# Selecting rows of small embedding tables: a far-off matmul and a maximum in place of masks and sums

**Profiler page.** One profiled execution on the slowest core, in us unless ns is written; L12 is line 12 of the kernel. 1 busy time (PEld: TensorE's weight loads), 2 busy tenths in 40 slices (PEclk: granted clock), 3 DMA queues, 4 the chain that ended last, 5 costly groups with the idle time before them and its releaser, 6 DMA issues.

```text
span 83.6 us, 1552 instructions; the slowest of 8 cores (81.9 to 83.6 us)
## 1 busy us (share of the span) xinstructions
PE 75.9 (91%) x597; PEld 67.1 (80%) x597; DVE 36.3 (43%) x84; ACT 30.4 (36%) x60; POOL 39.5 (47%) x58
## 2 busy tenths in 40 slices
PE   4999997079998999999999999999999799999980
PEld 1365992079677999999899989999997699999950
DVE  1583279584409808912880495079216120000010
ACT  3200060326325046742792476367415720001420
POOL 3498999899988998899899200000000000000000
PEclk9999999965579999999999999999999999999999
DMA  0789985182173128210399400000000000000000
GB/s 13 117 162 261 258 174 110 9 275 24 4 223 100 8 20 292 24 12 3 78 305 365 107 15 0 0 0 4 0 0 8 0 0 0 0 0 0 8 0 0
DMA packets 2313, 6.22 MB, mean 74 GB/s; under 512 B 1003, under 2 KB 1148, under 8 KB 2178
## 3 DMA queue, kind: packets, MB, share of 16 engines
q1 hardware_dynamic: 1446, 5.87, 24.9%
q0 software_dynamic: 832, 0.24, 4.1%
q10 hardware_dynamic: 28, 0.01, 0.0%
HBM read 6.09 MB, written 0.00 MB: 73 GB/s over the span
## 4 chain that ended last, share of the span: by engine, by line
PE 72%; DMA 9%; POOL 7%; ACT 3%; issue 3%; DVE 2%; DVEq 0%
PE b_l L553 31%; PE b_l L583 11%; PE b_g L566 7%; DMA xg<-in_table,idx 7%; POOL xg L294 6%; PE b_arr L538 5%; PE b_arr L472 3%; PE b_x L530 2%; DMA misc<-in_misc 2%; PE b_x L529 2%; PE b_g L503 2%; PE b_g L593 2%; PE b_l L503 1%; ACT g_sb L437 1%; PE b_x L544 1%
## 5 line engine op out<-in xcount | busy, mean ns | idle before, releaser
L294 POOL DMA_INDIRECT xg<-in_table,idx x26 | 32.2, 1239 | 6.4 <-issue 4.5
L553 PE MATMUL b_l<-w,prod 117*128 117x128 f32 (+1 forms) x224 | 30.8, 281 | 0.3 <-DVE prod L368 0.3
L553 PEld LDWEIGHTS b_l<-w,prod 117*128 117x128 f32 (+1 forms) x224 | 27.6, 191 | 1.5 <-issue 1.2
L368 DVE TENSOR_TENSOR prod<-arr,b_arr 117x384 f32<-117x384 f32 (+3 forms) x42 | 19.6, 504 | 20.8 <-ACT arr L425 18.2
L437 ACT ACTIVATE g_sb<-b_g 128x480 f32<-128x480 f32 (+1 forms) x11 | 9.8, 985 | 3.9 <-PE b_g L566 3.9
L425 ACT ACTIVATE arr<-b_arr 117x384 f32<-117x384 f32 (+1 forms) x18 | 7.8, 454 | 8.2 <-PE b_arr L538 7.5
L538 PE MATMUL b_arr<-x_parts,sels 128*117 128x384 f32 (+1 forms) x30 | 9.7, 385 | 0.0
L583 PE MATMUL b_l<-g_sb,w 128*128 128x128 f32 x78 | 9.0, 276 | 0.0
L583 PEld LDWEIGHTS b_l<-g_sb,w 128*128 128x128 f32 x78 | 8.8, 192 | 0.1
L472 PE MATMUL b_x<-warm 128*128 128x512 bf16 x12 | 5.5, 630 | 1.2 <-DVE warm L300 1.2
L566 PE MATMUL b_g<-xd,h_t 64*128 64x160 f32 x64 | 6.0, 315 | 0.6 <-ACT h_t L432 0.4
(11 more groups left out here) (78 smaller groups left out, 71.9 us busy)
## 6 DMA issues: line engine op xcount, KB each, us to landing
w<-in_w SPq DMA_DIRECT2D x3, 640.0 KB
wt<-in_wt SPq DMA_DIRECT2D x1, 1026.0 KB
w_raw<-in_w SPq DMA_DIRECT2D x1, 819.0 KB
w<-in_w SPq DMA_DIRECT2D x1, 576.0 KB
small<-in_small SPq DMA_DIRECT2D x1, 544.0 KB, 7.9
small<-in_small SPq DMA_DIRECT2D x1, 480.0 KB, 6.0
xg<-in_table,idx POOLq DMA_INDIRECT x26, 4.5
sels_raw<-in_sels SPq DMA_DIRECT2D x1, 298.2 KB, 8.4
```

The costliest lines, as they stand in the source:

```text
L294: pool.indirect_dma_start(xg[:, j, :], None, table, bass.IndirectOffsetOnAxis(ap=idx[0:KG, j:j + 1], axis=0)).then_inc(s_gather[p], 16)
L368: dve.tensor_tensor(prod[0:K, at % PROD_RING, 0:N], arr[p % 2][i][0:K, 0:N], b_arr[(ARRS * p + j) % BANKS][0:K, 0:N], ALU.mult).then_inc(s ...
L553: m = pe.matmul(b_l1[p % 2][:, g * H:(g + 1) * H], prod[0:K, at % PROD_RING, g * P:(g + 1) * P], w0[0:K, n * H:(n + 1) * H], start=(n == 0 ...
```

**Starting point.**

| what | value |
|---|---|
| median of 3 runs | 85.52 us (85.46 to 85.9) |
| the profiled execution: its own time | 85.47 us |
| its span on the slowest core (core 7; all cores 81.9 to 83.6) | 83.6 us |
| busy of the span: PE, PEld, DVE, ACT, POOL | 91%, 80%, 43%, 36%, 47% |
| granted TensorE clock, 7.58 to 13.00 us | 1.00 |
| granted TensorE clock, 17.20 to 21.70 us | 0.50 |
| granted TensorE clock, 21.70 to 25.50 us | 0.70 |
| granted TensorE clock from 25.50 us on | 1.00 |
| chain that ended last: PE, DMA, POOL, ACT | 72%, 9%, 7%, 3% |

**Reference program.**

```python
e = jnp.stack([tbl_f[ids[:, f]] for f in range(39)], axis=1)      # (1024, 39, 16)
x0 = h = e                                                        # two layers
for W in (W0, W1):                                                # (128, 39*39), (128, 39*128)
    h = jnp.einsum('bfd,bqd,hfq->bhd', x0, h, W.reshape(128, 39, -1))
    outs.append(h)
z = jnp.sum(jnp.concatenate(outs, axis=1), axis=2)                # (1024, 256)
h = relu(concatenate([z, dense_ctx], axis=1) @ W_top1 + b_top1)
y = relu(h @ W_top2 + b_top2) @ W_top3
```

**Patch.** The mask and the product with it are gone. The one-hot of the high part is made on VectorE in bf16, transposed by four matmuls, copied by ScalarE, and used as weights of a second matmul into the same PSUM columns: it takes 2^127 off every candidate row except the wanted one. VectorE then needs only a maximum over the candidates. The small tables are put in the opposite order (six of 8 candidates, then eight of 10), in six PSUM banks, no longer five; ScalarE and VectorE split the result bank by bank. The identity and the constants of the new matmul come in a DMA of their own, "early", on the ScalarE queue (416 columns of 2 bytes); the identity is no longer built on VectorE and no longer lies in sels, and low-id spreading waits for that DMA and works on 128 rows, not 14. The widening of sels moves from ScalarE to GpSimd, between the gathers of the first phase, which lose their spacers, and those of the second. Spare matmuls go from 6, 6, 6, 5 to 7, 6, 4, none. The sum that makes w0 and the first phase's low split move behind the copies of the small fields on VectorE.

```diff
-WARM = (6, 6, 6, 5)
+WARM = (7, 6, 4)
...
+        early = sb("early", [P, P + NFAR], U16)
+        ident_bf = early[:, 0:P].bitcast(BF16)
+        far = {nh: early[:, P + c:P + c + D * nh].bitcast(BF16) for nh, c in far_cols.items()}
...
-        hi_mask = sb("hi_mask", [P, SMALL, NHI])
+        hi_hot = sb("hi_hot", [P, 3 + 1, 4, 32], BF16)
+        hi_hot_t = sb("hi_hot_t", [P, 3 + 1, NB], BF16)
...
-            pool.memset(es[:, :, :], 0.0).then_inc(s_es0, 1)
-            pool.memset(es_parts[:, 0, :].bitcast(F32), 0.0).then_inc(s_es0, 1)
+            pool.memset(lo_bf[:, :], 0.0).then_inc(s_lo0, 1)
+            pool.memset(es_parts[:, :, :].bitcast(F32), 0.0).then_inc(s_es0, 1)
             pool.wait_ge(s_idx, 1)
             for p, (b0, nb, j0, jn) in enumerate(plan):
                 for j in range(j0, j0 + jn):
                     pool.indirect_dma_start(xg[:, j, :], None, table,
                                             bass.IndirectOffsetOnAxis(ap=idx[0:KG, j:j + 1], axis=0)).then_inc(s_gather[p], 16)
-                    pool.memset(spacer[:, j, :], 0.0)
+                    if p >= 1:
+                        pool.memset(spacer[:, j, :], 0.0)
+                if p == 0:
+                    pool.wait_ge(s_sel_in, 16)
+                    raw = sels_raw[:, :].bitcast(BF16)
+                    pool.tensor_copy(sels[:, 0:PICKS], raw[:, 0:PICKS]).then_inc(s_pick, 1)
+                    pool.tensor_copy(sels[:, PICKS:], raw[:, PICKS:]).then_inc(s_sel, 1)
...
-            dve.tensor_scalar(ident_bf[:, :], number[0:SMALL, :], row_no[0:SMALL, :], None, ALU.is_equal).then_inc(s_idbf, 1)
...
-            dve.tensor_tensor(hi_mask[:, :, :], hi_f[:, :].unsqueeze(2).broadcast_to([P, SMALL, NHI]),
-                              number[:, 0:NHI].unsqueeze(1).broadcast_to([P, SMALL, NHI]), ALU.is_equal).then_inc(s_hi, 1)
+            for k, (f, n, nh, c) in enumerate(banks):
+                block, r = hi_at(k)
+                dve.tensor_tensor(hi_hot[:, block:block + n, r, :], hi_f[:, f:f + n].unsqueeze(2).broadcast_to([P, n, 32]),
+                                  number.unsqueeze(1).broadcast_to([P, n, 32]), ALU.is_equal).then_inc(s_hi, 1)
...
-            def mask_rows(k):
+            def take_rows(k):
                 f, n, nh, c = banks[k]
                 dve.wait_ge(s_rows, k + 1)
-                if k == 0:
-                    dve.wait_ge(s_hi, 3)
-                dve.tensor_tensor(masked[k][:, :, :, :], b_small[k][:, 0:n * D * nh].rearrange("p (f d h) -> p f d h", d=D, h=nh),
-                                  hi_mask[:, f:f + n, 0:nh].unsqueeze(2).broadcast_to([P, n, D, nh]), ALU.mult).then_inc(s_masked, 1)
-            def sum_rows(k):
+                dve.tensor_reduce(es[:, :, f:f + n].rearrange("p d f -> p f d"),
+                                  b_small[k][:, 0:n * D * nh].rearrange("p (f d h) -> p f d h", d=D, h=nh), AX.X, ALU.max).then_inc(s_es, 1)
+            def small_low(k):
                 f, n, nh, c = banks[k]
-                dve.wait_ge(s_masked, k + 1)
-                if k == 0:
-                    dve.wait_ge(s_es0, 1)
-                dve.tensor_reduce(es[:, :, f:f + n].rearrange("p d f -> p f d"), masked[k][:, :, :, :], AX.X, ALU.add).then_inc(s_es, 1)
-            mask_rows(0)
+                dve.wait_ge(s_eshi, k + 1)
+                dve.tensor_tensor(es_parts[:, 1:, 32 + f:32 + f + n], es[:, :, f:f + n], es_parts[:, 1:, f:f + n].bitcast(F32),
+                                  ALU.subtract).then_inc(s_eslo, 1)
+            take_rows(0)
             for k in range(1, NSB):
-                mask_rows(k)
-                sum_rows(k - 1)
-            sum_rows(NSB - 1)
-            dve.wait_ge(s_eshi, 1)
-            dve.tensor_tensor(es_parts[:, 1:, 32:64], es[:, :, :], es_parts[:, 1:, 0:32].bitcast(F32), ALU.subtract).then_inc(s_eslo, 1)
+                take_rows(k)
+                small_low(k - 1)
+            small_low(NSB - 1)
...
-            split_low(0)
-            dve.wait_ge(s_w0, 16)
-            dve.tensor_tensor(w0[:, :], w0_raw[:, 0, :], w0_raw[:, 1, :], ALU.add).then_inc(s_w0r, 1)
...
             for k in (1, 3):
                 dve.wait_ge(s_str, k + 1)
                 dve.tensor_copy(*small_x(k)).then_inc(s_sxv, 1)
+                if k == 1:
+                    split_low(0)
+            dve.wait_ge(s_w0, 16)
+            dve.tensor_tensor(w0[:, :], w0_raw[:, 0, :], w0_raw[:, 1, :], ALU.add).then_inc(s_w0r, 1)
...
+            act.dma_start(early[:, :], early_in).then_inc(s_early, 16)
+            act.wait_ge(s_early, 16)
+            act.activation(ident[:, :], ident_bf, ACT.Copy).then_inc(s_idn, 1)
+            act.wait_ge(s_ht, 1)
+            act.activation(hi_hot_t[:, 0:3, :], b_hi[:, 0:3 * NB].rearrange("p (k b) -> p k b", b=NB), ACT.Copy).then_inc(s_htk, 1)
+            r = 32 * (NSB - 4)
+            act.activation(hi_hot_t[0:r, 3, :], b_hi[0:r, 3 * NB:4 * NB], ACT.Copy).then_inc(s_htk, 1)
...
+            act.wait_ge(s_es0, 1)
+            for k, (f, n, nh, c) in enumerate(banks):
+                act.wait_ge(s_es, k + 1)
+                act.activation(es_parts[:, 1:, f:f + n], es[:, :, f:f + n], ACT.Copy).then_inc(s_eshi, 1)
             split_high(0)
-            act.wait_ge(s_es, NSB)
-            act.activation(es_parts[:, 1:, 0:32], es[:, :, :], ACT.Copy).then_inc(s_eshi, 1)
...
+            def transpose_high():
+                pe.wait_ge(s_hi, 2 + NSB)
+                for k in range(3 + 1):
+                    r = 4 if k < 3 else NSB - 4
+                    hot = hi_hot[:, k, 0:r, :].rearrange("b r h -> b (r h)")
+                    m = pe.matmul(b_hi[0:32 * r, k * NB:(k + 1) * NB], hot, ident_bf, start=True, stop=True)
+                m.then_inc(s_ht, 1)
...
+                        to = b_small[k][:, i * w:(i + 1) * w]
+                        block, r = hi_at(k)
+                        r *= 32
+                        pe.matmul(to, onehot[:, f + i, :], small[:, c + i * w:c + (i + 1) * w], start=True, stop=False)
+                        m = pe.matmul(to, hi_hot_t[r:r + 32, block + i, :], far[nh][r:r + 32, :], start=False, stop=True)
...
             spare(WARM[0], b_x)
             spread_low_ids()
-            spare(WARM[1], b_x)
+            transpose_high()
+            spare(WARM[1], b_arr[0])
             look_up_small()
-            spare(WARM[2], b_l1[1])
+            spare(WARM[2], b_g[1])
             transpose_small()
+            pe.wait_ge(s_pick, 1)
             pick(0)
-            spare(WARM[3], b_arr[1])
             pe.wait_ge(s_sel, 1)
             pe.wait_ge(s_sxa, 2)
             pe.wait_ge(s_sxv, 2)
...
+    order = order[:BIG] + order[:BIG - 1:-1]
...
+    for nh, c in far_cols.items():
+        for r in range(0, P, 32):
+            far[r:r + nh, c:c + D * nh] = -FAR * (1 - _np.tile(_np.eye(nh, dtype=f32), (1, D)))
```

More of the change, by code:

```diff
@@ L42 @@
 W1_PIECES = 4
-WARM = (6, 6, 6, 5)
+WARM = (7, 6, 4)
 SPACE = 160
+FAR = 2.0 ** 127
 def pairs_of(nf):
@@ L76, in small_banks @@
         n = 1
-        while n < 3 and f + n < len(highs) and highs[f + n] == highs[f]:
-            n += 1
+        if highs[f:f + 3] == [highs[f]] * 3:
+            n = 3
         out.append((f, n, highs[f], col))
@@ L81, in small_banks, with far_columns, build @@
     return out, col
-def build(nc, misc_in, idf_in, table, small_in, sels_in, w0_in, w1_in, wt_in, wdense_in, out, highs, NF, D, M1, M2, ND):
+def far_columns(highs, D):
+    cols, c = {}, 0
+    for nh in sorted(set(highs)):
+        cols[nh] = c
+        c += D * nh
+    return cols, c
+def build(nc, misc_in, idf_in, early_in, table, small_in, sels_in, w0_in, w1_in, wt_in, wdense_in, out, highs, NF, D, M1, M2, ND):
     H = P
@@ L88, in build @@
     SMALL = NF - BIG
-    NHI = max(highs)
+    far_cols, NFAR = far_columns(highs, D)
     K1, K2 = M1 // P, M2 // P
@@ L109, in build @@
     assert K1 == BANKS + 1 and K2 == 2 and GROUP * D == P and NB == P and COLS <= 448 and GMAX * P <= 512 and GMAX * HALF_N <= 512
-    assert NSB == 5 and NBC == 4 and BIG <= 32 and SMALL <= 32 and KG <= P and D == 16
+    assert NSB == 6 and NBC == 4 and BIG <= 32 and SMALL <= 32 and KG <= P and D == 16
     W_T1, W_T2 = 2 * M1, K1 * M2
@@ L121, in sem @@
             return ctx.enter_context(nc.semaphore(name))
-        misc = sb("misc", [P, GATHERS + 1 + SMALL + 1 + SMALL + HALF_B], I32)
+        misc = sb("misc", [P, GATHERS + 1 + SMALL + 1 + 32 + HALF_B], I32)
         at = [0]
@@ L131, in build @@
         idx_raw, first_row, ids_b = part(GATHERS), part(1), part(SMALL)
-        row_no, number, mask = part(1).bitcast(F32), part(SMALL).bitcast(F32), part(HALF_B).bitcast(F32)
+        row_no, number, mask = part(1).bitcast(F32), part(32).bitcast(F32), part(HALF_B).bitcast(F32)
         ids_f = sb("ids_f", [SMALL, NB], I32)
@@ L135, in build @@
         lo_i = sb("lo_i", [SMALL, NB], I32)
-        lo_bf = sb("lo_bf", [SMALL, NB], BF16)
-        ident_bf = sb("ident_bf", [SMALL, SMALL], BF16)
```

(69 more changed lines are left out.)

**After the run.** The kernel now needs 5.7% more time.

The changed kernel takes 90.45 us (median; 89.9 to 91.42), the kernel before 85.71 us beside it: a ratio of 1.057, 95% interval 1.048 to 1.065, so about 4.8 us slower where 2.5 us faster was forecast.

The account below looks back on a forecast made before the run. TensorE runs almost without a gap from about 25 us, so prologue savings move the end if gathers keep up. Of 3.9 us at the first product, 2.2 to 2.8 pass, summed to up to 2.5: 83.0 us, 81.6 to 84.9.

Parts of the forecast that it names:

- The look-up was to start 1.2 us later: Prologue: with the early DMA and the high one-hot and its transposes added, the look-up starts 1.2 us later than 8.00.
- its rival: Prologue: early DMA lands 2 us late and the clock falls with no spares left; about 86.3 us, slower 0.10.
- was to add 1.5 us, 0.1 us per field: Look-up: with a second matmul per field it takes 1.5 us longer, to about 15.3 us.
- The clock was to hold: Transposes before phase 0: spares in a shorter gap mostly hold the clock; 16 transposes at full speed save some 1.5 us.
- not 1.7: Before phase 0: taking out the five spare matmuls that hold back the first phase saves up to 1.7 us.
- 3.9 us at the first product: End of the prologue: 0.7 us from earlier transposes, 1.5 from their speed and up to 1.7 from spares removed.
- Only 2.2 to 2.8 us were to get past the gathers: Later phases: with gathers 0.9 us late, only some 2.2 to 2.8 us of the gain can be passed on.
- its room of 2.1 and 1 us: Phase 3: rows in by 38.91, wanted by ScalarE at 40.98, 2.1 us of room; about 1 us more in queues.
- 0.9 for later gathers: GpSimd: the copies of sels outweigh the lost spacers, so later gathers come 0.9 us later.

**Why the prediction was wrong.**

The 4.8 us come from three costs that together outgrow a gain of about the size that was forecast: the constants of the new matmul land late, that matmul breaks up the look-up, and the clock is halved in the first phase. Undoing them one at a time took 2.55, 2.8 and 2.5 us off 90.3 us: loading the constants ahead of the tables (87.75 us), grouping the second matmuls (87.53 us), filling two gaps with spare matmuls, which work on zeros and only keep TensorE busy (87.8 us). With all three undone the kernel took 84.2 us (its two fastest executions of ten), and 85.7 before the change.

1. *The look-up was to start 1.2 us later.* It started 4.6 us later (12.61 us, before 8.00), and this step failed first. The spreading of the row numbers, which comes ahead of the look-up, had needed 7 KB and an identity made on VectorE; now it waits for a DMA of 106 KB, named early, issued at 1.42 us on another queue beside 1 MB of tables. It landed 6.4 us after its issue, at 7.85 us, and TensorE idled for 3.54 us. Issued ahead of the tables, on their queue, it landed at about 4.9 us, and the first product came 2.8 us sooner. The prediction named this DMA only in its rival, 2 us late; the spreading was 4.0 us late. The Trainium skill (DMA: Bandwidth & Descriptors, Queues, rings and completion order) says that each DMA engine takes turns, packet by packet, between the queue rows that have work. The trace agrees that a queue of its own gives no precedence; how the wait divides between turns and early's own short rows, no run here shows.

2. *The second matmul, one for each of 14 fields, was to add 1.5 us, 0.1 us per field.* It cost 0.32 us each: the look-up took 8.7 us, before 4.7, and 4.1 with the second matmul left out. The estimate had no row behind it, and it fits a matmul among its own kind: with three of a kind in a row a second matmul took 0.09 us, and three fields 1.15 us, no longer 1.74. What costs is alternation: a 128-row fp32 pair, then a 32-row bf16 matmul, and each weight load starts only with its own matmul. The Trainium skill (TensorEngine Tiling (Array Packing), Key Properties) says that changing the tiling mode drains TensorE. The trace agrees with a drain at each change; whether the rows or the type cause it was not tried.

3. *The clock was to hold, so the five spare matmuls before the first phase (phase 0) could go.* It held through the transposes (16 in 2.0 us, no longer 3.65), as forecast, but fell at about 26.6 us (0.60 granted from 26.30 to 28.00 us, 0.50 behind), after two gaps of 0.6 and 0.7 us in which TensorE waited for small copies. Phase 0 lost 2.6 us. With five spares in those gaps the clock stayed at 1.00 and the first twelve products took 1.58 us, no longer 2.89, from the same start. The five spares of before had stood in the way less than forecast: they held TensorE to 23.49 us, but the copy that phase 0 needs ended only at 22.41, so taking them out could save some 1.1 us, not 1.7; and behind them the clock was back at 1.00 (from 25.50 us). The prediction's rival, slower at 86.3 us with a chance of 0.10, had both the late DMA and this fall of the clock; the price of the second matmul was not in it.

4. *Behind the look-up time was to be saved: 3.9 us at the first product, or 6.6 without the 1.2 and 1.5 us of cost.* This was right. The transposes start 1.07 us behind the look-up, no longer 4.57, as VectorE's maxima and splits follow it bank by bank; and from the transposes to the first product it takes 5.7 us, no longer 8.3. That is 6.1 us.

5. *Only 2.2 to 2.8 us were to get past the gathers, the indirect DMAs that fetch the big fields.* The 2.2 is its room of 2.1 and 1 us less 0.9 for later gathers; the 2.8 follows from no row. This limit did not act, since the change ended later, but it is real: in the run with all three costs undone the first product came 4.9 us earlier than before on the slowest core, ScalarE waited up to 4.85 us for gathered rows in phases 1 to 4, and the end came 1.5 us earlier. The gathers of the later phases start 1.2 us later with the change (12.82 us, before 11.64), as GpSimd first converts sels, the constants that pick the rows, and waits for their DMA until 11.44; 0.9 was forecast.

So the new way of selecting rows did not itself make the kernel slower: with early ahead of the tables and the gaps filled the kernel took 85.0 us, 1% less than before (ratio 0.983 to 0.996). How much of that the maximum alone gives, apart from the split by banks, no run shows. The slow-down came with where its constants were loaded, how its matmuls were ordered, and which spares were taken out.

**What to carry to other kernels.**

When a change moves a small constant from an engine that makes it to a DMA, ask what that DMA queues beside, and issue it ahead of the bulk loads if the first step waits for it. Price an added matmul by what it does to its neighbours' weight loads, not by its columns, and keep matmuls of one kind together. Before spare matmuls are taken out, look at the granted clock of the stage behind them, and put spares into the gaps where nothing waits for them.

**What the runs showed of the hardware that was not expected.**

- Two idle gaps of 0.6 and 0.7 us came before the fall of the clock from 2.4 to 1.2 GHz, which cost phase 0 2.6 us; with spare matmuls in those gaps the granted clock stayed at 1.00.
- Early in both kernels the granted clock reads 1.00, but matmuls take twice as long: six spares of 512 columns took 2.74 us at 5.47 us, before, and 1.46 us at 12.66 us. The duration is the surer reading there. In the run with all three costs undone the same six spares took 1.47 us on four cores and 2.30 to 2.74 us on the other four, with 1.00 granted on all.
- A 128-row fp32 pair followed by a 32-row bf16 matmul costs 0.58 us in alternation and 0.38 us (1.15 / 3) in groups of three, for 128 columns.
